# Cross-attention with an image-prompt branch: the order of the turned maxima, of K's and Q's pieces, and of the image-prompt scores

## The diff under test

- ScalarE copies the turned maxima (nmT) before the exponentials of units 4 and 9, not after.
- SyncE's queue sends the first half's maxima before the first group of K's stack, not after it.
- Among the pieces in the shared bank, Q's first two tiles move to unit 2 and the projection half OUT1 to unit 3; VectorE's reading of OUT1 moves along.
- K's twelve matmuls run in another order: the eight that read the high context part first, behind its semaphore, then the four that read the low part, behind theirs.
- On VectorE the last three operations of the image-prompt scores (sum, maximum, subtraction) move from unit 8 to unit 9, behind that unit's row maximum.
- On GpSimd the repetition of the Gram blocks comes before K's blocks, and K's blocks wait for the split of the first half's maxima; the low context part waits for the subtraction of the image-prompt scores.

```diff
--- before.py
+++ after.py
@@ -59,7 +59,7 @@
 STACK_DMAS = 2 * PARTS
 
 Q01, Q2, K_ROWS, K_TRANSPOSED, VG, PIP, TILE2, TILES01, OUT0, OUT1 = range(10)
-PIECES = [(K_ROWS, 1), (K_TRANSPOSED, 1), (OUT1, -3), (Q01, 2), (PIP, -2), (TILE2, -2), (TILES01, -2),
+PIECES = [(K_ROWS, 1), (K_TRANSPOSED, 1), (Q01, 2), (OUT1, -3), (PIP, -2), (TILE2, -2), (TILES01, -2),
           (VG, 1), (OUT0, -2), (Q2, 2)]
 PASSES = range(-2, B + 3)
 BANK_ORDER = [(piece, b + off) for b in PASSES for piece, off in PIECES if 0 <= b + off < B]
@@ -345,8 +345,8 @@
                 store(b - 3)
                 load_back(b - 1)
                 q_stack(b + 1, 2)
+                max_rows(b, 0)
                 k_stack(b + 1, 0)
-                max_rows(b, 0)
                 k_stack(b + 1, 1)
                 k_stack(b + 1, 2)
                 q_stack(b + 1, 3)
@@ -410,10 +410,15 @@
                 elif piece == K_ROWS:
                     if b == 0:
                         pe.wait_ge(wk_split, 1)
+                    pe.wait_ge(c_high, b + 1)
+                    for k in range(KE):
+                        for n, w in enumerate((Wkhi, Wklo)):
+                            mm(sharedP[0:T, 0:C], chi[:, k, 0:T], w[:, k, :], start=k == 0 and n == 0, stop=False,
+                               skip_group_check=True)
                     pe.wait_ge(context_low, b + 1)
-                    last = products_of(sharedP[0:T, 0:C], [
-                        (c[:, k, 0:T], w[:, k, :]) for k in range(KE)
-                        for c, w in ((chi, Wkhi), (chi, Wklo), (clo, Wkhi))])
+                    for k in range(KE):
+                        last = mm(sharedP[0:T, 0:C], clo[:, k, :], Wkhi[:, k, :], start=False, stop=k == KE - 1,
+                                  skip_group_check=True)
                 elif piece == K_TRANSPOSED:
                     if b == 0:
                         pe.wait_ge(consts_in, N_CONSTS)
@@ -690,11 +695,11 @@
                     piece, off = PIECES[s]
                     if piece in BEFORE_EXP:
                         bank_piece(piece, b + off)
+                    if s % HALF == HALF - 1:
+                        max_rows(b, s // HALF)
                     exp_unit(*unit(b, s + 1))
                     if s == 8:
                         roots(b - 1)
-                    if s % HALF == HALF - 1:
-                        max_rows(b, s // HALF)
                     if piece not in BEFORE_EXP:
                         bank_piece(piece, b + off)
                     exp_transposed(*unit(b, s - 6))
@@ -885,6 +890,11 @@
                     return
                 dve.wait_ge(rnorm_done, b + 1)
                 v.tensor_tensor(cosn[:], zlo[b % 2][:, :, 0:N_IP], per_head(rnorm), ALU.mult).then_inc(cos_done, 1)
+
+            def ip_shift(b):
+
+                if not is_batch(b):
+                    return
                 dve.wait_ge(cos_done, b + 1)
                 dve.wait_ge(exp_done, UNITS * (b + 1))
                 v.tensor_tensor(fused[:], sip[b % 3][:], cosn[:], ALU.add).then_inc(fused_done, 1)
@@ -954,6 +964,8 @@
             for b in PASSES:
                 for s in range(UNITS):
                     row_max(*unit(b, s + 1))
+                    if s == 9:
+                        ip_shift(b - 1)
                     if s in (3, 8):
                         max_high(b, s // HALF)
                     if s == 4:
@@ -961,7 +973,7 @@
                     y_times_p(*unit(b, s - 8))
                     if s in (3, 8):
                         max_low(b, s // HALF)
-                    if s == 2:
+                    if s == 3:
                         output(b - 3, 1)
                     if s == 5:
                         low_output(b - 2, TILE2)
@@ -1117,11 +1129,15 @@
                 if b == -1:
                     ip_context(0)
                 if b > -1:
+                    g_blocks(b)
+                    if is_batch(b):
+                        pool.wait_ge(nm_split, 2 * b + 1)
                     k_blocks(b + 1)
-                    g_blocks(b)
                 low_q(b + 2, Q01)
                 vip_blocks(b - 1)
                 high_context(b + 2)
+                if is_batch(b - 1):
+                    pool.wait_ge(fsh_done, b)
                 low_context(b + 2)
                 divide(b - 1)
                 ip_context(b + 2)
```

## What the kernel has to compute

```python
q = heads(hidden_states @ W_q)                      # x: 32 x 256 x 320
k_t, v_t = heads(text_ehs @ W_k), heads(text_ehs @ W_v)    # 116 x 512 each batch
probs_t = softmax(q @ k_t.T * attn_scale)
text_out = probs_t @ v_t
k_ip, v_ip = heads(ip_ehs @ W_k_ip), heads(ip_ehs @ W_v_ip)  # 4 x 512
attn_scores = q @ k_ip.T * attn_scale
qsem = l2norm(probs_t @ text_ehs)
sem = qsem @ l2norm(ip_ehs).T
probs_ip = softmax(attn_scores + 0.5 * sem) * spatial_mask[:, None]
out = (text_out + probs_ip @ v_ip) @ W_out + b_out + hidden_states
```

## Baseline

| | |
|---|---|
| time, median of 3 runs | 989.09 us (988.76 to 994.15) |
| profiled execution | 990.04 us, span 988.2 us |
| TensorE busy | 897.6 us (91%) |
| VectorE busy | 779.2 us (79%) |
| ScalarE busy | 720.5 us (73%) |
| GpSimd busy | 493.5 us (50%) |
| mean granted clock of TensorE | 0.977 of full speed |
| chain that ended last | PE 50%, DVE 16%, ACT 15%, issue 8%, SP queue 5%, DMA 4% |

### One profiled run, no edit

One profiled execution on the slowest core, in us unless ns is written; L12 is line 12 of the kernel. 1 busy time (PEld: TensorE's weight loads), 2 busy tenths in 40 slices (PEclk: granted clock), 3 DMA queues, 4 the chain that ended last, 5 costly groups with the idle time before them and its releaser, 6 DMA issues.

```text
span 988.2 us, 24574 instructions
## 1 busy us (share of the span) xinstructions
PE 897.6 (91%) x6698; PEld 850.7 (86%) x6698; DVE 779.2 (79%) x3880; ACT 720.5 (73%) x2637; POOL 493.5 (50%) x578
## 2 busy tenths in 40 slices
PE   5479899989999999999999999999999999999895
PEld 4378899988989998898999988989998898999884
DVE  2747788878888888887888888888888888888883
ACT  3267887767878777778777777877777778877761
POOL 2545556535556554455565545556554545564110
PEclk9779999999999999999999999999999999999996
DMA  7335444344545444455444345554434455433310
GB/s 246 97 105 128 122 122 124 97 100 129 141 128 129 118 104 104 128 137 136 126 125 114 93 122 132 142 125 126 117 97 114 130 140 131 131 97 93 77 59 27
DMA packets 71255, 116.47 MB, mean 118 GB/s; under 512 B 15360, under 2 KB 45520, under 8 KB 71120
## 3 DMA queue, kind: packets, MB, share of 16 engines
q1 hardware_dynamic: 70592, 114.75, 44.2%
q10 hardware_dynamic: 528, 0.17, 0.1%
HBM read 41.79 MB, written 10.81 MB: 53 GB/s over the span
## 4 chain that ended last, share of the span: by engine, by line
PE 50%; DVE 16%; ACT 15%; issue 8%; SPq 5%; DMA 4%; DVEq 0%; ACTq 0%
PE sharedP L391 17%; PE yP L517 13%; ACT prob L649 9%; PE stP L503 7%; SPq L283 5%; DVE nm L801 4%; DMA qs<-nmT 4%; PE scoresP L478 4%; PE sharedP L429 3%; DVE yp L834 3%; PE sharedP L431 3%; ACT probT L665 2%; PE sharedP L433 2%; DVE oTlo L930 1%; DVE y_both L944 1%
## 5 line engine op out<-in xcount | busy, mean ns | idle before, releaser
L649 ACT ACTIVATE prob<-scoresP,nm 128x116 f32<-128x116 f32 x1280 | 354.7, 373 | 0.0
L517 PE MATMUL yP<-rhs,probT 116*128 116x138 f32 x2560 | 354.7, 281 | 0.0
L517 PEld LDWEIGHTS yP<-rhs,probT 116*128 116x128 f32 x2560 | 324.7, 190 | 1.9 <-issue 0.2
L834 DVE SCALAR_TENSOR_TENSOR yp<-yP,prob 128x116 f32<-128x116 f32 x1280 | 277.1, 271 | 26.0 <-PE yP L517 22.4
L801 DVE TENSOR_REDUCE nm<-scoresP 128x4 f32<-128x464 f32 x320 | 202.7, 634 | 38.9 <-PE scoresP L478 35.3
L665 ACT ACTIVATE probT<-stP 116x512 f32<-116x512 f32 x320 | 194.9, 609 | 42.6 <-PE stP L503 39.3
L503 PE MATMUL stP<-qs,ks 100*116 100x256 f32 x640 | 140.3, 300 | 40.1 <-ACT nmT L658 30.8
L503 PEld LDWEIGHTS stP<-qs,ks 100*116 100x116 f32 x640 | 92.2, 180 | 59.4 <-ACT nmT L658 43.1
L478 PE MATMUL scoresP<-ks,qs 96*128 96x240 f32 x640 | 135.8, 294 | 5.3 <-ACT prob L649 3.7
L646 ACT COPY sip<-scoresP 128x16 f32<-128x16 f32 x320 | 57.1, 178 | 91.2 <-DVE nm L801 91.2
L1030 POOL CAST cvhi<-cT 128x464 fp32r<-128x464 f32 x31 | 17.7, 570 | 191.8 <-PE sharedP L433 191.8
(11 more groups left out here) (135 smaller groups left out, 1840.1 us busy)
## 6 DMA issues: line engine op xcount, KB each, us to landing
xT<-in_xt SPq DMA_DIRECT2D x32, 384.0 KB, 3.5
qs<-qhi SPq DMA_DIRECT2D x128, 96.0 KB, 2.1
ks<-kdhi SPq DMA_DIRECT2D x128, 90.0 KB, 2.5
xn_both<-in_x SPq DMA_DIRECT2D x32, 320.0 KB, 5.7
out_y<-y_both SPq DMA_DIRECT2D x32, 320.0 KB, 4.1
qs<-qhi SPq DMA_DIRECT2D x128, 64.0 KB, 2.8
cT<-in_ctxt SPq DMA_DIRECT2D x32, 240.0 KB, 3.7
ks<-kdhi SPq DMA_DIRECT2D x128, 60.0 KB, 2.0
```

The costliest lines, as they stand in the source:

```text
L517: last = mm(yP[u % 2][:, q, h * YW:(h + 1) * YW], probT[:, u % 2, h, q * P:(q + 1) * P], rhs[b % 2][:, PAIR_AT[u], h * ZW:h * ZW + YW], st ...
L649: last = nc.scalar.activation(prob[:, u, k, :], sc[:, k, 0:T], ACT.Exp, bias=nm[:, u // HALF, k // 2, k % 2, u % HALF:u % HALF + 1])
L834: last = v.scalar_tensor_tensor(yp[:, 2 * q + h, :], yP[u % 2][:, q, at:at + T], 1.0, prob[:, u, 2 * q + h, :], ALU.mult, ALU.mult, accum_ ...
```

## Forecast, written ahead of the run

TensorE, busy 91% of the span, was taken as the bound; 0.25 + 0.3 + 0.1 = 0.65 us a batch at best, about 0.45 us likely, times 32 gave 14 us and so 975 us, range 958 to 991 us.

## On the chip

Change in run time: +0.74%.

The changed kernel took 997.21 us (median, 996.17 to 1004.01) against 990.85 us (986.41 to 994.48) for the kernel before on the same chip: ratio 1.0074, interval 1.0048 to 1.0101. It is slower by 0.7%. Both profiled executions show a mean granted TensorE clock of 0.977, so the clock does not explain it.

What follows compares the result with a forecast made beforehand.

Steps and rivals of the forecast that it cites:

- K's high part first and Q ahead of the projection half: K's matmul order and Q's tiles before the projection half: shifts waits without removing work, sized 0.
- The copy ahead of the exponentials: ScalarE's copy of the maxima first: K's path begins at most 0.25 us earlier in unit 9; 0.3 us in unit 4.
- The maxima ahead of K: SyncE's queue: takes away the 0.40 us wait in unit 6, not in every batch; 0.1 us on average.
- the freed VectorE: GpSimd's waits free VectorE's split of the maxima, 0.90 us for 20 columns; gain 0 to 0.1 us.
- VectorE off TensorE's path: At the split of the maxima, VectorE isn't what TensorE waits for; freeing it gives 0 to 0.1 us.
- The strongest way to the other side: Unit 2's Q tiles wait for x's low part, K's stack late: 0.3 us a batch net loss, 999 us; slower 0.12.

## Afterwards

### Why the prediction was wrong

The forecast was 975 us with 958 to 991 as the range and 0.70 for faster; measured were 997.2 us against 990.9, slower by 0.7%.

**The step that failed.** The sum gave "K's high part first and Q ahead of the projection half" a size of 0, as a move of waits that removes no work. The main cause of the measured outcome is that very swap, of Q's first two tiles into unit 2 and of the projection half OUT1 into unit 3. With the two pieces swapped back and all else of the change kept, the kernel took 966.4 us: the swap costs 31 us, 1.0 us a batch, and turns a gain of 24 us into a loss of 6. The other half of the term was rightly 0: K's twelve matmuls take 1.86 us in the new order and 1.85 us in the old. The swap works in two ways, and the wait for x is the larger.

- Q's first tiles in unit 2 need GpSimd's low part of x. TensorE starts them 1.44 us (median) after the start of the products ahead of them, where 0.85 us is enough: 16.7 us in all. With GpSimd not held for the image-prompt probabilities ahead of x, the kernel took 988.3 us, 8.9 us less, and the x wait was 7.7 us. The prediction had read x as 0.1 us late at that place. The swap alone makes the wait 0.22 us a batch. The other 0.37 us come from the change's own hold on GpSimd: x's low part ends 5.32 us after K's start instead of 4.95, since the held low context part pushes GpSimd's qlo beside VectorE's two operations on the image-prompt probabilities, which then take 1.06 us for 0.52 us. This last step is read from the traces; the changed kernel without that hold was not run.
- In SyncE's in-order queue the store stands behind VectorE's reading of OUT1, and behind the store stand two loads, three transfers of Q's stack and then the maxima. A unit's delay of OUT1 thus delays the maxima. They left 17.0 us after Q2's end, where before it was 16.5 us with three K transfers still ahead of them, and TensorE's wait for them grew from 7.2 us to 24.5 us. With the store and the loads put behind the maxima the kernel took 985.9 us, 11.4 us less. Half of the wait came back as one for the low part of the output's tiles (12.2 us), the next limit.

With both alterations the kernel took 976.2 us, near the sum of the two gains. 9.8 us of the swap's cost remain, 7.2 of them still the x wait; 2.6 us stay open.

The swap alone, put into the kernel before, took 1051.4 us, 61 us more: there the K transfers too stand ahead of the maxima, and TensorE stood 2.60 us for them in the pass looked at.

**The copy ahead of the exponentials (forecast: 0.25 us in unit 9 and 0.3 us in unit 4).** Right in its path and nearly in its sum, not in its parts. Alone it gave 15.5 us, 0.49 us a batch. The copy no longer makes the transposed scores wait (30.8 us gone), ScalarE now stands until the transposes end, and in unit 9 K waits instead, 29.1 us where 6.6 us stood before. There ScalarE's path to K takes 1.96 us as before and begins 0.42 us after the transposes' start instead of 0.56: 0.14 us, not 0.25. In unit 4 it is 0.53 us, not 0.3, of which the longer wait for the transfer (14.7 us where it was 7.2) takes some back.

**The maxima ahead of K (forecast: 0.1 us) and the freed VectorE (0 to 0.1 us).** With the pieces swapped back, the change took 966.4 us, 7.7 us or 0.24 us a batch less than the copy alone. The wait for the transfer is 2.6 us in the first and 14.7 us in the second: once the copy is early, the transfer is what counts, and the forecast had priced it as if it weren't. That the whole 7.7 us come from it was not shown; the VectorE and GpSimd moves and K's order weren't run by themselves.

**VectorE off TensorE's path.** Right in kind: its cast of 20 columns went from 915 to 177 ns at the median and its busy time from 779.2 to 738.6 us in the changed kernel, which was slower all the same. The Trainium skill, SBUF — State Buffer, section "SBUF: two separate sides", says that VectorE and GpSimd share one pair of ports under an exclusive lock, so that a VectorE cast may stand for a whole GpSimd instruction. The traces agree: the cast is long in the kernels where GpSimd's splits run beside it (915 and 1058 ns at the median) and short where those are made to wait (177 ns). In the kernel before, each of 56 casts looked at ended 0.03 or 0.04 us after the GpSimd instruction that ran beside it. The one of 511.04 to 511.94 has this one beside it, which ends at 511.91:

```profile
510.56 1.35 POOL L993 TENSOR_TENSOR kdlo<-klo,headmask 128x696 fp32r<-128x696 f32 x1
```

**The strongest way to the other side.** It named the low part of x in unit 2 and K's stack coming late, together 0.3 us more a batch than is won, and 999 us, with a chance of 0.12; 997.2 were measured. The wait for x was there, with 0.59 us a batch. Its other half did not show: no wait for K's transfers is among TensorE's in the changed kernel. What came late was the maxima, by the queue, which it did not name. That 999 is so near is in part luck: it left out the queue, worth 11.4 us, and the forecast put the gain of the rest at 14 us, where it was 24.

### What to carry to other kernels

When a piece moves in one engine's list, follow what its last reader releases in every other queue, the transfer queue above all: what stands behind the released entry moves too, wanted or not. A slot whose input ends within 0.1 us of the engine's arrival (508.41 against 508.31 here) has no slack; moving other work into it means pricing that input as a wait. Measure such a wait from start to start of the groups around it, against a kernel in which nothing holds the second: the listed idle time gave 0.33 us here where the wait cost 0.58. And once the largest wait is taken away, price the second one again: it is no longer hidden behind the first.

### What the hardware showed beside

With the swap alone TensorE's busy time rose from 897.6 to 920.3 us with the same matmuls, and the mean granted clock fell from 0.977 to 0.957. 20.5 of the 22.7 us fall on the products and on the text Gram matrix with V (the pieces right behind the wait for the maxima). One stretch of that kernel, by TensorE's wait and in windows of 2 us (busy PE, PEld, DVE, ACT, POOL, granted clock, DMA share, GB/s):

```profile
242.84 0.77 PE L503 MATMUL stP<-qs,ks 100*116 100x256 f32 x2 [1.72 <-DVE zlo L845]
243.41 2.04 PE L517 MATMUL yP<-rhs,probT 116*128 116x138 f32 x8
```

```profile
240.00:242.00 2.00, 1.12 (x10) 0.93 (x9) 0.99 (x10) 1.91 (x7) 0.60 (x1) 1.00 0.56 135
242.00:244.00 2.00, 1.16 (x5) 1.16 (x6) 1.34 (x3) 0.35 (x1) 0.00 (x0) 0.71 0.62 148
244.00:246.00 2.00, 2.00 (x10) 1.89 (x9) 0.51 (x5) 1.32 (x6) 0.00 (x0) 0.50 0.42 104
```

TensorE was busy 2.28 of 4 us around a wait of 1.72 us, and the granted clock then stood at 0.50, which is 1.2 GHz, for the whole of the next 2 us: eight matmuls with their usual 1.10 us took 2.04 us. The Trainium skill, TensorE: Matmul & The Clock Gate, section "Part 1: The HAM clock gate", gives these two states, 1.2 and 2.4 GHz, and nothing between them for this activity gate; the rows agree, with 0.71 as a stretch that holds a part of each. Between 100 and 940 us, 13 windows of 10 us lie under 0.99 in this kernel, one in the kernel before (200 to 210 us, behind a wait of 1.52 us) and none in the changed kernel, whose waits for the maxima are 1.3 us at most. The length of the wait alone does not decide it. Of the 27 waits over 1.3 us in this stretch, ten (1.41 to 2.49 us) were followed by a lower clock; the longest, 2.89 us, was not. So in this kernel the waits cost more than themselves: 22.7 us of busy time on top of 38.0 us of idle time.
